# Stream mixing split over three engines, gate weights rounded behind a norm, and cosines multiplied out of PSUM

**Trace summary.** How to read it: one execution, slowest core, us unless ns; L and a number is a source line. 1 busy time by engine, 2 the same in 40 slices (tenths; PEclk the granted TensorE clock), 3 DMA queues, 4 the chain that set the end, 5 groups by cost and what they waited for, 6 DMA issues and landing times.

```text
span 1524.6 us, 23524 instructions
## 1 busy us (share of the span) xinstructions
PE 1433.3 (94%) x7314; PEld 1177.7 (77%) x7314; DVE 1076.9 (71%) x2447; ACT 820.4 (54%) x2074; POOL 590.8 (39%) x611
## 2 busy tenths in 40 slices
PE   7999999998899969999999999879999999999986
PEld 6778888876588837787788778668888888888862
DVE  4687667796587968767766776757676676776662
ACT  5656666654212227557655755636556666566440
POOL 3654544531022236557555655424223133132010
PEclk9999999999899969999999999999999999999998
DMA  8011110100323222221321221320201201111000
GB/s 310 1 70 70 70 69 23 46 32 5 148 84 124 83 70 98 97 97 56 116 106 52 99 97 56 124 97 1 84 14 70 80 18 69 46 50 61 1 1 28
DMA packets 30126, 107.65 MB, mean 71 GB/s; under 512 B 3847, under 2 KB 13191, under 8 KB 22104
## 3 DMA queue, kind: packets, MB, share of 16 engines
q1 hardware_dynamic: 30040, 106.58, 19.1%
HBM read 97.07 MB, written 9.50 MB: 70 GB/s over the span
## 4 chain that ended last, share of the span: by engine, by line
PE 56%; issue 17%; DVE 14%; POOL 8%; ACT 3%; POOLq 0%; DMA 0%; DVEq 0%; SPq 0%; ACTq 0%
PE bank L180 11%; PE bank L181 11%; PE bank L182 11%; PE bank L1684 7%; PE bank L1670 3%; POOL yss L1347 2%; PE bank L1628 2%; PE bank L310 2%; POOL tmp L158 1%; PE bank L333 1%; DVE tmp L164 1%; PE bank L1171 1%; DVE q L703 1%; PE bank L279 1%; DVE qT L882 1%
## 5 line engine op out<-in xcount | busy, mean ns | idle before, releaser
L158 POOL TENSOR_TENSOR tmp<-tmp,sin 128x512 f32<-128x512 f32 x80 | 116.0, 1450 | 228.5 <-ACT tmp L151 228.5
L1944 DVE SCALAR_TENSOR_TENSOR logit<-bank,qss,amask 128x512 f32<-128x512 f32 x128 | 91.4, 748 | 86.2 <-PE bank L182 84.9
L182 PE MATMUL bank<-wo_low,att_high 128*128 128x512 f32 x384 | 150.6, 392 | 0.0
L1684 PE MATMUL bank<-probT,v 128*128 128x256 f32 x512 | 123.6, 384 | 1.2 <-ACT probT L1790 1.2
L1866 POOL TENSOR_TENSOR qss<-qss,half 128x4 f32<-128x4 f32 x32 | 34.8, 1089 | 226.9 <-DVE qss L1930 226.9
L1790 ACT ACTIVATE probT<-bank 128x512 f32<-128x512 f32 x128 | 69.5, 595 | 86.2 <-PE bank L1670 86.1
L1781 ACT ACTIVATE prob<-logit,rmax 128x512 f32<-128x512 f32 x128 | 91.5, 716 | 38.7 <-DVE rmax L1948 38.7
L1528 PE MATMUL bank<-kT,wg 128*128 128x256 f32 x512 | 110.9, 379 | 0.5 <-ACT prob L1546 0.5
L1528 PEld LDWEIGHTS bank<-kT,wg 128*128 128x128 f32 x512 | 97.1, 190 | 14.0 <-ACT prob L1546 0.9
L180 PE MATMUL bank<-l_wo_high,att_high 128*128 128x512 f32 x256 | 104.7, 409 | 2.9 <-DVE att_low L571 1.5
L1684 PEld LDWEIGHTS bank<-probT,v 128*128 128x128 f32 x512 | 94.0, 190 | 13.9 <-issue 1.8
(11 more groups left out here) (260 smaller groups left out, 4148.2 us busy)
## 6 DMA issues: line engine op xcount, KB each, us to landing
wq<-in_l_wq SPq DMA_DIRECT2D x16, 1024.0 KB, 5.9
wo<-in_l_wo SPq DMA_DIRECT2D x16, 1024.0 KB, 4.9
wkv<-in_l_wkv SPq DMA_DIRECT2D x16, 512.0 KB, 5.5
wg<-in_l_wg SPq DMA_DIRECT2D x8, 1024.0 KB, 5.0
wq<-in_x_wq SPq DMA_DIRECT2D x8, 1024.0 KB, 7.3
wo<-in_x_wo SPq DMA_DIRECT2D x8, 1024.0 KB, 5.0
kT<-in_x_wkv SPq DMA_DIRECT2D x8, 512.0 KB, 4.4
kv_keys<-logit SPq DMA_DIRECT2D x8, 512.0 KB, 4.8
```

Source lines behind the costliest of these rows:

```text
L158: eng.tensor_tensor(halves(tmp[4 + j % 2]), halves(tmp[2 + j % 2]), per_batch(sin), ALU.mult).then_inc(sem(f"{l}_sinp"), 1)
L182: return eng.matmul(dst, a_high, b_low, start=False, stop=stop)
L1684: last = pe.matmul(bank[VALUE_BANKS[s % 2]][:, 0:L], v[at][:, b * CT + kt, :], probT[s % 2][:, kt, :], start=(kt == 0), stop=(kt == CT - 1))
L1944: dve.scalar_tensor_tensor(logit[s % 2][:, c, :], bank[3 + c][:, :], qss[p][:, 1, h, 2 * b + c:2 * b + c + 1], amask[:, c, :], ALU.mult, A ...
```

**Old kernel.**

| what | value |
|---|---|
| time before, median of 3 (lowest, highest) | 1529.22 us (1524.73, 1529.40) |
| the profiled execution's own time | 1526.58 us |
| its span | 1524.6 us |
| busy: PE, DVE, ACT, POOL | 94%, 71%, 54%, 39% |
| cosine multiplies (L164), stretch 20 to 340 us | 37, mean 1141 ns |
| shortest cosine multiplies seen there | 0.61 and 0.68 us |
| ScalarE, 128x128 out of PSUM (L1276) | mean 284 ns |
| Sinkhorn iterations, first to last | 420.80 to 511.0 us |

**Task.**

```python
x = _layernorm(x + _L0_attn_ref(...))    # causal attention: 32 query heads, 8 key heads, head width 128
#   q = q * cos + _rotate_half(q) * sin   (k likewise), softmax(q k^T) v, then @ wo.T
x = _layernorm(x + _L0_xattn_ref(...))   # fake-quantised product with the context
x = _layernorm(x + _L0_ffn_ref(...))     # stream mixing:
#   H_res = sinkhorn_log(x_norm @ W_res.T + base)            # 50 iterations on 4x4 per token
#   H_pre, H_post = softmax(...), softmax(...)
#   H_res = (1 - g) * I + g * H_res
#   y = einsum('btnc,btn->btc', x_streams, H_pre) @ W_branch
#   x_mixed = einsum('btij,btjc->btic', H_res, x_streams)
#   return x_mixed + einsum('btc,btn->btnc', y, H_post)      # 4 streams of 128 columns
x = _layernorm(x + _L1_attn_ref(...))    # gated linear attention, which reads Wq, Wk, Wv, Wg, Win
```

**Modification.** In the causal attention the straight copy is left out: ScalarE makes only the two swapped halves, and VectorE multiplies the projection by the cosines straight out of PSUM, ahead of the normalising of the step. TensorE waits for that product (`l0_cosp`) where it waited for the copies before a bank is written again. In the mixing, the sum over `H_pre` is made by ScalarE (16 scalings out of PSUM) and TensorE (16 matmuls with the identity), and the products with `H_post` by ScalarE (16 more), all during the Sinkhorn iterations; VectorE keeps 16 operations a tile. Two units of the key and value projection go ahead of the first and second norm's transposes. The second layer's first query weights are rounded at the end of the causal attention, ahead of the first norm, and its first gate weights behind the third norm's rows. The loads of these weights are issued earlier.

```diff
@@ rope_psum_copies
-            eng.activation(tmp[j % 2][:, :], src[:, :], ACT.Copy)
+            if l == "l1":
+                eng.activation(tmp[j % 2][:, :], src[:, :], ACT.Copy)
...
+        def rope_cos_part(eng, l, g, j, src):
+            eng.wait_ge(sem(f"{l}_unproj"), 5 * g + j + 1)
+            eng.tensor_tensor(halves(tmp[j % 2]), halves(src), per_batch(cos),
+                              ALU.mult).then_inc(sem(f"{l}_cosp"), 1)
@@ l0_vector, in step s (before residual_add and normalise)
+                    if s < 2 and not first:
+                        rope_cos_part(dve, "l0", g, s + 3, bank[(6, 0)[s]])
+                    if 4 <= s <= 6 and not last:
+                        rope_cos_part(dve, "l0", n, s - 4, bank[(1, 0, 1)[s - 4]])
@@ mix_vector
+            dve.wait_ge(sem("branch_part"), 2 * NT)
             for t in range(NT):
-                y, acc = tmp[4 + t], qT[0][:, t, :]
...
+                acc = tmp[4 + t]
...
-                    y_at = mark(dve.tensor_scalar(y[:, 0:P], yj, pre, None, ALU.mult) if j == 0 else
-                                dve.scalar_tensor_tensor(y[:, 0:P], yj, pre, y[:, 0:P], ALU.mult, ALU.add))
                     for i in range(STREAMS):
...
+                        to = x[:, t, i * P:(i + 1) * P] if j == STREAMS - 1 else acci
...
+                        at[i] = done[t] = mark(dve.scalar_tensor_tensor(to, xj, h, acci, ALU.mult, ALU.add))
-                for i in range(STREAMS):
-                    done[t] = mark(dve.scalar_tensor_tensor(x[:, t, i * P:(i + 1) * P], y[:, 0:P],
-                                                  soft[:, 0, t * 8 + 4 + i:t * 8 + 5 + i],
-                                                  acc[:, i * P:(i + 1) * P], ALU.mult, ALU.add))
...
+        def branch_pre(act, t):
...
+            for j in range(STREAMS):
+                last = act.activation(tmp[t][:, j * P:(j + 1) * P], bank[BRANCH_BANKS[t]][:, j * P:(j + 1) * P],
+                                      ACT.Copy, scale=soft[:, 0, t * 8 + j:t * 8 + j + 1])
+        def branch_post(act, t):
+            for i in range(STREAMS):
+                last = act.activation(tmp[4 + t][:, i * P:(i + 1) * P], bank[6][:, t * P:(t + 1) * P],
+                                      ACT.Copy, scale=soft[:, 0, t * 8 + 4 + i:t * 8 + 5 + i])
+        def mix_branch_sums(pe):       # in the second group of kv_tensor
+            for t in range(NT):
+                pe.wait_ge(sem("branch_part"), t + 1)
+                for j in range(STREAMS):
+                    last = pe.matmul(bank[6][:, t * P:(t + 1) * P], ident[:, :], tmp[t][:, j * P:(j + 1) * P],
+                                     start=(j == 0), stop=(j == STREAMS - 1))
@@ sink_scalar, in window i behind key and value copy k
+                    if i < 2 and k < 2:
+                        branch_pre(act, 2 * i + k)
+                    if i == 2 and k == 2:
+                        act.wait_ge(sem("branch"), NT + 1)
+                        branch_post(act, 0)
+                        branch_post(act, 1)
+                    if i == 3 and k < 2:
+                        branch_post(act, k + 2)
@@ l0_scalar, end of the last group
                     headed(7)
+                    l1_high_queries(act)
@@ dt_scalar, behind the four xT_high copies
+            l1_high_gates(act)
@@ l1_gpsimd
-            pool.wait_ge(sem("high_part"), L1_HIGH + 2)
+            pool.wait_ge(sem("ln_x"), NT * 3)
+            pool.wait_ge(sem("high_part"), L1_HIGH + 2 + KC)
             low_weights(pool, "split", l1_wg[0], l1_wg[1], wg[0])
@@ the engines' programs
             l0_scalar(act)
+            kv_copy(act, 0)
             ln_scalar(act, 0)
+            kv_copy(act, 1)
...
-            l1_high_first(act)
...
             l0_gpsimd(pool)
+            l1_gpsimd_first(pool)
             ln_gpsimd(pool, 0)
...
-            l1_gpsimd_first(pool)
...
             l0_tensor(pe)
+            kv_tensor_first(pe, 0)
             ln_tensor(pe, 0)
             cross_tensor(pe)
+            kv_tensor_first(pe, 1)
```

More of the change, by code:

```diff
@@ L159, in rope_sin_part @@
                               ALU.mult).then_inc(sem(f"{l}_sinp"), 1)
+        def rope_cos_part(eng, l, g, j, src):
+            eng.wait_ge(sem(f"{l}_unproj"), 5 * g + j + 1)
+            eng.tensor_tensor(halves(tmp[j % 2]), halves(src), per_batch(cos),
+                              ALU.mult).then_inc(sem(f"{l}_cosp"), 1)
         def rope_sum(eng, l, g, j, dst):
-            eng.wait_ge(sem(f"{l}_unproj"), 5 * g + j + 1)
-            eng.tensor_tensor(halves(tmp[j % 2]), halves(tmp[j % 2]), per_batch(cos),
-                              ALU.mult).then_inc(sem(f"{l}_cosp"), 1)
+            if l == "l1":
+                rope_cos_part(eng, l, g, j, tmp[j % 2])
             eng.wait_ge(sem(f"{l}_cosp"), 5 * g + j + 1)
@@ L275, in value @@
                     if due(5 * n - 1):
-                        pe.wait_ge(sem("l0_unproj"), 5 * n - 1)
+                        pe.wait_ge(sem("l0_cosp"), 5 * n - 1)
                 for t in tiles:
@@ L343, in out_early @@
                     else:
-                        pe.wait_ge(sem("l0_unproj"), 5 * n + t + 2)
+                        pe.wait_ge(sem("l0_cosp"), 5 * n + t + 2)
                     out_split(pe, "l0", bank[t], t, [0, 1, 2, 3], (l0_wo_high, wo_low[p]))
@@ L351, in out_late @@
                     else:
-                        pe.wait_ge(sem("l0_unproj"), 5 * g + 5)
+                        pe.wait_ge(sem("l0_cosp"), 5 * g + 5)
                     out_split(pe, "l0", bank[3 - t], t, [0, 1, 2, 3], (l0_wo_high, wo_low[1 - p]))
@@ L361, in body @@
                     if s == 1 and first:
-                        query(0, 0, 3, bank[0], ("l0_unproj", 2))
+                        query(0, 0, 3, bank[0], ("l0_cosp", 2))
                     if s == 0 and not first:
@@ L368, in body @@
                         if s == 3:
-                            key(n, ("l0_unproj", 3) if first else ("l0_added", 4 * g - 1))
+                            key(n, ("l0_cosp", 3) if first else ("l0_added", 4 * g - 1))
                         if s == 4:
-                            query(n, 1 - p, 0, bank[0], ("l0_unproj", 5) if first else ("l0_added", 4 * g))
+                            query(n, 1 - p, 0, bank[0], ("l0_cosp", 5) if first else ("l0_added", 4 * g))
                         if s == 5:
-                            query(n, 1 - p, 1, bank[1], ("l0_unproj", 5 * n + 1))
+                            query(n, 1 - p, 1, bank[1], ("l0_cosp", 5 * n + 1))
                         if 1 <= s <= 4:
@@ L398, in l0_tensor @@
             query(0, 0, 0, bank[0], None)
-            query(0, 0, 1, bank[1], ("l0_unproj", 1))
+            query(0, 0, 1, bank[1], ("l0_cosp", 1))
             pe.wait_ge(sem("ld_const"), 6 * 16)
@@ L593, in body @@
                     if first and s < 2:
+                        rope_cos_part(dve, "l0", 0, s + 2, bank[(1, 6)[s]])
                         rope_sum(dve, "l0", 0, s + 2, qT[0][:, s + 1, :])
+                    if first and s == 2:
+                        rope_cos_part(dve, "l0", 0, 4, bank[0])
+                    if s < 2 and not first:
+                        rope_cos_part(dve, "l0", g, s + 3, bank[(6, 0)[s]])
+                    if 4 <= s <= 6 and not last:
+                        rope_cos_part(dve, "l0", n, s - 4, bank[(1, 0, 1)[s - 4]])
                     if s == 0 and not first:
@@ L631, in l0_vector @@
             dve.wait_ge(sem("ld_const"), 6 * 16)
-            rope_sum(dve, "l0", 0, 0, kT[0][:, 0:T])
-            rope_sum(dve, "l0", 0, 1, qT[0][:, 0, :])
+            for j, to in enumerate((kT[0][:, 0:T], qT[0][:, 0, :])):
+                rope_cos_part(dve, "l0", 0, j, bank[1 - j])
+                rope_sum(dve, "l0", 0, j, to)
             piped_groups(nc.vector, body)
@@ L816, in mix_vector @@
                 else:
-                    last.then_inc(sem("sink_zuv"), 1)
+                    last.then_inc(sem("mix_ready"), 1)
             dve.wait_ge(sem("soft_exp"), 1)
@@ L822, in mix_vector @@
             rb = soft[:, 1, 16:24].rearrange("p (t k) -> p t k", t=NT).unsqueeze(3).broadcast_to([P, NT, 2, 4])
-            step(dve, dve.tensor_tensor(e, e, rb, ALU.mult))
+            dve.tensor_tensor(e, e, rb, ALU.mult).then_inc(sem("mix_ready"), 1)
             dve.wait_ge(sem("soft_exp"), 2)
@@ L849, in mix_vector @@
                                           zsm[:, 0, :].unsqueeze(1).broadcast_to([P, NT, 16]), ALU.mult, ALU.add))
-            count = [0]
             def mark(ins):
-                count[0] += 1
-                ins.then_inc(sem("mixed"), 1)
-                return count[0]
+                tally[0] += 1
+                ins.then_inc(sem("vector_step"), 1)
+                return tally[0]
             done = [0] * NT
             def stats(t):
-                dve.wait_ge(sem("mixed"), done[t])
+                dve.wait_ge(sem("vector_step"), done[t])
```

(87 more changed lines are left out.)

**After the run.** The edit saved 1.4% of the run time.

The changed kernel takes 1506.59 us (median of 4 runs, 1506.34 to 1509.31) against 1529.31 us for the kernel before (4 runs, 1524.73 to 1530.96), a ratio of 0.986 with a 95% interval of 0.9836 to 0.9884. That is 22.7 us less; 14.3 us less and a time of 1509 to 1522 us had been forecast. The profiled execution of the changed kernel took 1506.34 us (span 1504.5), 20.2 us less than the profiled one of before. That one (1526.58 us) lies 2.7 us under its kernel's median, so the two traces show 20.2 of the 22.7 us.

A forecast was written before the change was run, and what follows sets the result against it. The prediction took the mixing to be bound by VectorE alone and the causal attention by TensorE from the fourth group on; 12.3 + 1 - 2 + 3 = 14.3 us less gave 1515 us, with 1509 to 1522 for eight times in ten.

The forecast's parts named there:

- A cheaper cosine gains nothing where TensorE is full, and 3 us elsewhere: Causal attention: no gain from the fourth group on; 3 us less at the start and in the second and seventh groups.
- TensorE's 2.9 us of gaps: Second group of the causal attention: gaps with VectorE behind them, which a multiply out of PSUM partly closes.
- The mixing: 12.3 us less: Behind the last Sinkhorn iteration: 32 pieces leave VectorE, 8.5 us, and GpSimd's query split moves away, 3.8 us.
- a 3.8 us hold: Mixing: one group of four took 4.90 us under GpSimd's query split; moving the split takes off 3.8 us.
- The first norm: 2 us more: First norm: GpSimd's power waits behind the moved query split and starts near 384.5 us instead of 382.43.
- The third norm: 1 us less net: Third norm: scaling without the gate weights' split gives about 2 us, of which 1 is given back.
- the transposes set the pace: Third norm: once the gate weights' split no longer holds the scaling, transposes limit it, about 2 us less.
- The cost that I gave back: Behind the third norm: the gate weights' split meets VectorE's short chain of row operations, 1 us.
- The way to the other side: Scalings delay Sinkhorn 9 us, cosines cost TensorE 0.1 us per projection, plus two 4 us costs: 1534 us; slower 0.03.
- its two smaller parts: In the slower case: the early split costs 4 us, and holding VectorE in the row chain 4 more.

**Why the prediction was right or wrong.**

**Outcome and main causes.** The change took 22.7 us off 1529.31 us, where 14.3 had been forecast. Two parts carry it, each run alone: the cosines out of PSUM and ahead of the normalising took the kernel to 1521.34 us from 1528.12 (0.9954), and the shared mixing took it to 1523.48 from 1529.56 (0.9956). These sum to 0.90%, and the whole change gives 1.4%. In the two profiled executions the causal attention, where the cosines lie, gives 10.3 us and the mixing stretch 11.8. The 0.5% beyond the two parts I put down to the companions, the moved weight roundings and early units. One of them was run: with the gate weights' rounding put back ahead of the third norm the changed kernel took 1514.22 us, 7.6 more. The others were not undone one by one.

Read from the two profiled executions, the forecast's terms missed by this: the cosines gave 7.3 us more than their 3, the mixing 0.5 less than its 12.3, the first norm with what follows it cost 0.8 less than its 2, and the third norm gave 2.7 more than its 1; 4.4 us that no term held went again far behind. That makes 20.2 us instead of 14.3.

**"A cheaper cosine gains nothing where TensorE is full, and 3 us elsewhere": the step that failed.** I had put the cosine multiplies at 3 us less for the causal attention. This term measured 10.3 us, from 376.45 to 366.15 us at the last attention remainder, and 11.6 us with the cosines alone. The first half was nearly right: a group in which TensorE is full fell by 0.2 us, from 43.35 to 43.11. The size elsewhere was too small: 3.6 us in the second group, 3.0 in the seventh (of which under 2 may be a granted clock of 0.96 in the kernel before), 1.6 up to the first score and 1.1 from there to the second group. I had priced only a multiply that is no longer held, and only as closing a part of TensorE's 2.9 us of gaps in the window from 60 to 106 us. That window cut across two groups; the second group taken by itself lasted 48.24 us, 4.9 more than one in which TensorE is full, and lasts 44.62 now. And I had left the new place unpriced: in a step of the second group VectorE idled 0.72 us for ScalarE's exponentials ahead of the normalising, and the multiply now fills that. In the changed kernel, with the multiply put back behind the normalising 4.0 us came back; with the copy in SBUF read again, 6.5 us; with the copy made but not read, none.

**What holds the multiply.** Of the 40 multiplies of the kernel before, which read the copy in SBUF, 17 ran while GpSimd was idle and took 0.68 to 0.69 us each (no row has the 0.61 us that I had listed as the shortest); the 23 that ran beside a GpSimd operation took 1.42 us on average and up to 1.78. In the changed kernel, which reads PSUM, 32 of 40 ran beside one and none took over 0.69 us. So it isn't SBUF that is slower to read, but GpSimd that holds a multiply with both inputs there. The Trainium skill, on the page "SBUF — State Buffer" in the section "Who interferes with whom", states that a VectorE instruction with two SBUF inputs contends with a GpSimd instruction that reads SBUF, and that one with at most one SBUF input, outside the two-port modes, does not. The trace agrees, with these numbers.

**"The mixing: 12.3 us less" was right in size, and what the gain hangs on was seen in part.** From the first piece to the last statistics it fell from 31.6 to 19.8 us, 11.8 less, with pieces at 0.27 us and no held group. That the 48 replacements lie in the Sinkhorn stretch at no cost, with the two early units to make room, held as well: 89.60 us against 89.45, and 90.91 with the mixing alone, where the units were not moved. I had counted the query split's move as the end of a 3.8 us hold and not as what lets the rest through: with the mixing alone in the kernel before, the third norm's power started at 543.92 us where it had started at 544.05, since it stood behind that split. And TensorE doesn't run dry with the first mixing piece, as I had written: it projects keys and values until 530.82 us, 18.9 us into VectorE's 31.6. In the changed kernel it ends them at 523.61 us, 0.9 us behind VectorE's last statistics. A unit takes 3.45 us, so with both units back in this stretch TensorE would reach the norm's transposes about 7 us later (an estimate, no run shows it).

**"The first norm: 2 us more" was right in direction**: the power waited 1.1 us for the moved query split. TensorE, with a key and value unit in that gap, went through the quantised product at a granted clock of 1.00, where the kernel before had 0.74 between 385 and 395 us, and at the second norm the lead was back at 10.7 us, 1.5 more than at the first. The unit's own part in this is small: the cosines alone, which have no such unit, gained 1.0 us between the same norms (11.6 to 12.6). The mixing's first products then ran at 0.58 in the changed kernel and at 0.81 in the kernel before, and by the last Sinkhorn update 1.8 us of the lead were gone again. Up to the first Sinkhorn update 1.2 us were lost in all. I had priced no clock in any of this.

**"The third norm: 1 us less net" was too small.** From its power to the next attention's first power it took 53.3 us instead of 57.1, 3.7 less. The norm itself gave 4.1, from the power to the rounding of its columns (544.05 to 552.63, and 523.27 to 527.76), of which I had 2 ("the transposes set the pace"). I had not seen that TensorE would no longer run dry: it idled 1.40 us before the transposes instead of about 16, its granted clock stayed at 1.00 (2.4 GHz) instead of 0.50 from 540 to 550 us and 0.63 in the next ten, sixteen transposes took 1.94 us, and eight products with `win`, the next layer's input weights, 3.59 instead of 5.89. The Trainium skill, on the page "TensorE: Matmul & The Clock Gate" in the section "What's actually happening", has the idle array at 1.2 GHz and the busy one at 2.4; by that the trace agrees. The cost that I gave back was real and larger than 1 us: the gate weights' split held VectorE's row operations at 1.66 us instead of 0.68, and that chain took 11.2 us (531.51 to 542.66) instead of 6.6 (558.67 to 565.31).

```profile
534.08 2.70 POOL L1018 TENSOR_TENSOR l_wg_low<-wg,l_wg_high 128x512 fp32r<-128x512 f32 x2 [9.81 <-ACT l_wg_high L1012]
534.49 1.14 DVE L1085 TENSOR_SCALAR qT<-qT 32x512 f32<-32x512 f32 x1 [1.53 <-ACT qT L1064]
...
535.66 1.66 DVE L1087 SCALAR_TENSOR_TENSOR qT<-qT 32x512 f32<-32x512 f32 x1
```

These are GpSimd and VectorE of the changed kernel behind the third norm. TensorE in the kernel before, its window, and TensorE in the changed kernel:

```profile
546.72 1.09 PE L670 MATMUL bank<-ident,x 128*128 128x128 f32 x4 [15.90 <-DVE x L658]
...
552.75 5.89 PE L1017 MATMUL bank<-xT,win 128*32 128x512 f32 x8 [0.78 <-ACT xT L688]
540.00:550.00 10.00, 2.76 (x11) 1.99 (x12) 8.81 (x20) 2.31 (x5) 5.95 (x5) 0.50 0.00 0
```
```profile
527.88 3.59 PE L1046 MATMUL bank<-xT,win 128*32 128x512 f32 x8 [0.94 <-ACT xT L703]
```

**Not in the forecast: 4.4 us lost again far behind the change.** The lead stays between 24.5 and 24.6 us to within 25 us of the fourth norm, is 22.5 at that norm and 20.1 behind it, though both kernels run the same instructions there. Windows of the changed kernel and then of the kernel before, at the same places of the program: ahead of the norm, and from 1.4 us behind its power.

```profile
946.50:961.50 15.00, 11.83 (x55) 10.41 (x56) 6.43 (x23) 7.50 (x25) 8.06 (x8) 0.77 0.85 315
975.00:985.00 10.00, 8.19 (x28) 6.84 (x29) 5.68 (x10) 2.39 (x4) 0.07 (x1) 0.53 0.16 66
985.00:995.00 10.00, 9.76 (x49) 8.19 (x48) 4.96 (x9) 3.33 (x6) 1.98 (x2) 0.83 0.15 52
```
```profile
971.00:986.00 15.00, 11.79 (x64) 10.56 (x64) 6.74 (x24) 8.43 (x27) 9.48 (x9) 0.89 0.82 316
997.50:1007.50 10.00, 8.20 (x36) 7.11 (x37) 6.13 (x11) 3.47 (x6) 0.05 (x1) 0.82 0.15 60
1007.50:1017.50 10.00, 9.56 (x53) 7.78 (x52) 5.16 (x10) 3.98 (x9) 1.98 (x2) 1.00 0.15 52
```

The granted clock stood at 0.77, 0.53 and 0.83 where the kernel before had 0.89, 0.82 and 1.00. From 946.5 to 996 us the changed kernel was granted 0.79, and the kernel before 0.89 from 971 to 1018; the shares lost, times the stretches, differ by about 5 us of TensorE's time (an estimate), enough for the 4.4. Why the clock comes back later was not tried. It differs from kernel to kernel with the same instructions: around this norm the cosines alone lost 1.2 us, and the changed kernel with the copy made but not read lost 5.9; in the last stage the cosines alone lost 2.0 us and the changed kernel none. So a few microseconds of a single pair of traces, and of a single run, can be this alone.

**The way to the other side**, in which the scalings delay the Sinkhorn iterations and the later release of banks holds TensorE, did not come: the iterations took 0.15 us more, and no group of the causal attention got longer. Of its two smaller parts one came: the gate weights' split held VectorE's row operations for 4.5 us, near the 5 (the 1 given back and 4 more) that it had there.

**What to carry to other kernels.**

Price a VectorE operation by where it stands as well as by how long it takes: one put into a wait that the engine has anyway cost nothing here, and one that read its projection straight out of PSUM wasn't held by GpSimd, so that the two together took 1.7 us off a step of 6.3. Before a stage's gain is put into a sum, follow the engine programs behind it for what the next stage needs, because here a norm's one-microsecond power behind a 5 us split left 0.1 us of the 7.7 by which its input came earlier. And look for whether work moved earlier keeps TensorE running up to the next stage, since its clock can then pay beyond what the moved work does.

**What was not expected of the hardware.**

- Behind the mixing stage, with TensorE idle for 1.40 us instead of 15.90 and a granted clock of 1.00 instead of 0.50, 16 transposes took 1.94 us, against 4.4 us of busy time in the kernel before, and eight 128x512 products 3.59 us against 5.89.
- The granted clock falls in both kernels at places where the instructions are the same, but for different lengths. Around the fourth norm the lead moved by 4.4 us with no other difference in sight.
- A 128x512 multiply on VectorE with both inputs in SBUF took 0.68 us while GpSimd was idle and 1.42 us on average beside a GpSimd operation; with one input in PSUM it took 0.68 us beside one as well.
- ScalarE's 0.59 us copy, 40 times, 23.6 us of its busy time in a stage of 376, was worth nothing by the run that made it without reading it.
